# Another order for every engine's round in a pipelined delta-rule attention stage

### What does this kernel compute?

```python
h = rmsnorm(x, norm1_w[l])
q, k, v = (silu(h @ W).reshape(..., H, DK) for W in (Wq, Wk, Wv)); q, k = l2norm(q), l2norm(k)
beta = sigmoid(h @ Wb) * 2.0
# for each of the 4 steps: S = S + beta * k (v - S k)^T;  o = S q
o = rmsnorm(o, onorm_w)
x = x + o @ Wo
h = rmsnorm(x, norm2_w[l])
g, y = split(h @ Wg, 2)                 # 2 x 352 columns
x = x + silu(g) * y @ Wd
# after both layers: x = rmsnorm(x, final_norm_w)
```

### What was edited?

The work is the same; the lists of four engines are put in another order. On TensorE the three gate matmuls stand between the three turns (transposes), and the projection comes last but one. VectorE adds the MLP's sum right after the sum of squares, puts the three k.k products between the root's instructions, scales the outputs right after the root, and takes the query sums and solve steps later. ScalarE scales the rows of x first, takes the copies between the gates' silus, and squares x of item r-1 in the middle of the projection. GpSimd takes the norm factors before the weighted values.

```diff
@@ -1468,6 +1468,18 @@
                 nc.vector.wait_ge(D5["osq_ready"], m + 1)
                 link(nc.vector.tensor_reduce(mso, osq.rearrange("p (t h k) -> p t h k", t=C, k=DK), AX_X, ALU.add))
 
+            def mark(ins):
+                chain_at["dve"] += 1
+                ins.then_inc(dve_chain, 1)
+                return chain_at["dve"]
+
+            def key_product(n, s_):
+                if item(n):
+                    k = qkv[n % 2][:, :, P:2 * P]
+                    m = C - 1 - s_
+                    nc.vector.tensor_tensor(prod[:, KK_AT[s_]:KK_AT[s_] + m], k[:, s_ + 1:],
+                                            k[:, s_:s_ + 1].to_broadcast([P, m, P]), ALU.mult)
+
             def head_factors(n):
 
                 m = n - 1
@@ -1480,7 +1492,20 @@
                     nc.vector.tensor_scalar(epsq[n % 2], ss[:, :, 0, :], 1e-6, 1e-12, ALU.mult, ALU.add)
                     last = nc.vector.tensor_scalar(ssk, ss[:, :, 1, :], 1e-6, None, ALU.add)
                 link(last)
-                dve_rsqrt(root[:, lo:hi], root_in[:, lo:hi], root_tmp[:, lo:hi])
+                y, v, t = root[:, lo:hi], root_in[:, lo:hi], root_tmp[:, lo:hi]
+                at = mark(nc.vector.tensor_scalar(t.bitcast(I32), v.bitcast(I32), 1, None, ALU.logical_shift_right))
+                key_product(n, 0)
+                nc.vector.wait_ge(dve_chain, at)
+                at = mark(nc.vector.tensor_scalar(y.bitcast(I32), t.bitcast(I32), -1.0, RSQRT_MAGIC, ALU.mult, ALU.add))
+                key_product(n, 1)
+                nc.vector.wait_ge(dve_chain, at)
+                for k in range(3):
+                    at = mark(nc.vector.scalar_tensor_tensor(out=t, in0=y, scalar=-0.5, in1=y, op0=ALU.mult, op1=ALU.mult))
+                    if k == 0:
+                        key_product(n, 2)
+                    nc.vector.wait_ge(dve_chain, at)
+                    link(nc.vector.tensor_tensor(t, t, v, ALU.mult))
+                    link(nc.vector.scalar_tensor_tensor(out=y, in0=t, scalar=1.5, in1=y, op0=ALU.add, op1=ALU.mult))
                 if item(n):
                     nc.vector.scalar_tensor_tensor(out=hkf, in0=th[:, n % 2], scalar=1.0, in1=rk, op0=ALU.add,
                                                    op1=ALU.mult).then_inc(D5["h_ready"], 1)
@@ -1499,14 +1524,10 @@
                 nc.vector.tensor_reduce(coef[:, n % 2, 6:16], hk(prod[:, 6:16]), AX_X, ALU.add
                                         ).then_inc(D5["coef_ready"], 1)
 
+            def key_sums(n):
+                link(nc.vector.tensor_reduce(coef[:, n % 2, 0:6], hk(prod[:, 0:6]), AX_X, ALU.add))
+
             def key_coefs(n):
-                k = qkv[n % 2][:, :, P:2 * P]
-                for s_ in range(C - 1):
-                    m = C - 1 - s_
-                    last = nc.vector.tensor_tensor(prod[:, KK_AT[s_]:KK_AT[s_] + m], k[:, s_ + 1:],
-                                                   k[:, s_:s_ + 1].to_broadcast([P, m, P]), ALU.mult)
-                link(last)
-                link(nc.vector.tensor_reduce(coef[:, n % 2, 0:6], hk(prod[:, 0:6]), AX_X, ALU.add))
                 nc.vector.wait_ge(D5["h_ready"], 2 * n + 2)
                 for s_ in range(C - 1):
                     a = coef[:, n % 2, KK_AT[s_]:KK_AT[s_] + C - 1 - s_]
@@ -1566,38 +1587,36 @@
             for r in ROUNDS:
                 if item(r):
                     sum_squares(r)
+                if item(r - 3):
+                    nc.vector.wait_ge(D5["wd_done"], r - 2)
+                    add_psum(r - 3, 2)
                 if item(r - 1):
                     sum_outputs(r - 1)
                 if item(r) or item(r - 1):
                     head_factors(r)
-                if item(r - 3):
-                    nc.vector.wait_ge(D5["wd_done"], r - 2)
-                    add_psum(r - 3, 2)
-                if item(r):
-                    query_coefs(r)
                 if item(r - 1):
                     scale_outputs(r - 1)
+                if item(r - 2):
+                    gated(r - 2, 0)
                 if item(r):
+                    key_sums(r)
                     key_factors(r)
+                    query_coefs(r)
                     key_coefs(r)
-                    solve(r, 0)
                 if item(r - 1):
                     nc.vector.wait_ge(D5["wo_done"], r)
                     add_psum(r - 1, 1)
                 if item(r):
-                    solve(r, 1)
-                if item(r - 2):
-                    gated(r - 2, 0)
-                if item(r):
-                    solve(r, 2)
+                    solve(r, 0)
                 if item(r - 2):
                     gated(r - 2, 1)
+                    gated(r - 2, 2)
                 if item(r):
+                    solve(r, 1)
+                    solve(r, 2)
                     late_outputs(r)
                 if item(r - 3, LAST):
                     finish(r - 3)
-                if item(r - 2):
-                    gated(r - 2, 2)
             for c in range(C):
                 norm_aggr(c)
 
@@ -1622,6 +1641,9 @@
 
                     nc.scalar.wait_ge(D5["step_ready"], (C - 1) * (n - 1))
                 for t in range(C):
+                    if t == 2 and item(n - 2):
+                        nc.scalar.wait_ge(D5["u_ready"], u_at("out", n - 2))
+                        squares("x", n - 2)
                     nc.scalar.wait_ge(D5["qkv_done"], C * n + t + 1)
                     src = bank[4 + t % 2]
                     nc.scalar.activation(qkv[n % 2][:, t, :], src[:, 0:3 * P], ACT.Silu, scale=ssq[:, 0, t:t + 1])
@@ -1655,15 +1677,12 @@
                                      ACT.Silu).then_inc(D5["sg_ready"], 1)
 
             for r in ROUNDS:
+                if item(r - 2):
+                    scale_rows("x", r - 2, D5["xh2_ready"])
                 if item(r - 1):
                     square_outputs(r - 1)
                 if item(r - 2):
-                    scale_rows("x", r - 2, D5["xh2_ready"])
                     copy_cols(h2T, "x", r - 2, "r2w")
-                if item(r + 1):
-                    copy_cols(hT, "h", r + 1, "r1w")
-                if item(r - 1):
-                    copy_cols(oT, "o", r - 1, "onorm")
                 if item(r + 1):
                     nc.scalar.wait_ge(D5["u_ready"], rows_at(r + 1))
                     squares("h", r + 1)
@@ -1675,14 +1694,19 @@
                     squares("f", r - 3)
                 if item(r - 2):
                     silu(r - 2, 0)
+                if item(r + 1):
+                    copy_cols(hT, "h", r + 1, "r1w")
+                if item(r - 2):
                     silu(r - 2, 1)
+                if item(r - 1):
+                    copy_cols(oT, "o", r - 1, "onorm")
+                if item(r - 2):
+                    silu(r - 2, 2)
                 if item(r + 1):
                     project(r + 1)
-                if item(r - 1):
+                elif item(r - 1):
                     nc.scalar.wait_ge(D5["u_ready"], u_at("out", r - 1))
                     squares("x", r - 1)
-                if item(r - 2):
-                    silu(r - 2, 2)
 
         def delta_pool():
             def factors(what, n):
@@ -1718,10 +1742,6 @@
                 o = hk(XH5[:, :, n % JT, :])
                 part = hk(parts)
                 plink(nc.gpsimd.tensor_tensor(o, spread(n, KQ_AT[0], C), u[:, 0:1].to_broadcast([P, C, H, DK]), ALU.mult))
-                if item(n + 1):
-                    factors("h", n + 1)
-                if item(n - 3, LAST):
-                    factors("f", n - 3)
                 nc.gpsimd.wait_ge(D5["step_ready"], (C - 1) * n + 1)
                 plink(nc.gpsimd.tensor_tensor(part[:, 0:C - 1], spread(n, KQ_AT[1], C - 1),
                                               u[:, 1:2].to_broadcast([P, C - 1, H, DK]), ALU.mult))
@@ -1733,13 +1753,13 @@
             for r in ROUNDS:
                 if item(r):
                     query_products(r)
+                if item(r + 1):
+                    factors("h", r + 1)
+                if item(r - 3, LAST):
+                    factors("f", r - 3)
+                if item(r):
                     weighted_values(r)
                     outputs(r)
-                else:
-                    if item(r + 1):
-                        factors("h", r + 1)
-                    if item(r - 3, LAST):
-                        factors("f", r - 3)
                 if item(r - 1):
                     factors("x", r - 1)
 
@@ -1803,24 +1823,24 @@
             for r in ROUNDS:
                 if item(r - 2):
                     turn("x", r - 2)
+                    gated(r - 2, 0)
                 if item(r + 1):
                     turn("h", r + 1)
+                if item(r - 2):
+                    gated(r - 2, 1)
                 if item(r - 1):
                     turn("o", r - 1)
                 if item(r - 2):
-                    gated(r - 2, 0)
+                    gated(r - 2, 2)
                 if item(r - 1):
```

(3 more changed lines are left out.)

### Where does the old version spend its time?

One profiled execution on the slowest core, in us unless ns is written; L12 is line 12 of the kernel. 1 busy time (PEld: TensorE's weight loads), 2 busy tenths in 40 slices (PEclk: granted clock), 3 DMA queues, 4 the chain that ended last, 5 costly groups with the idle time before them and its releaser, 6 DMA issues.

```text
span 860.2 us, 11336 instructions
## 1 busy us (share of the span) xinstructions
PE 601.3 (70%) x3348; PEld 472.4 (55%) x3348; DVE 494.8 (58%) x1405; ACT 346.8 (40%) x952; POOL 328.6 (38%) x425
## 2 busy tenths in 40 slices
PE   5188887287881887870499983457777757479997
PEld 4177776244781777760366971234445435246697
DVE  5745333646557343336776355987777783477532
ACT  2034434144730444341367504345445533146750
POOL 3167766561421677664200014553444431250000
PEclk9999999559995899995699997567887787759999
DMA  7821111300062111114400000000000000130001
GB/s 207 254 85 54 52 45 44 107 1 0 28 204 90 44 54 50 45 43 153 146 1 1 1 1 0 1 1 0 1 0 1 0 0 1 35 112 1 1 1 50
DMA packets 41247, 41.21 MB, mean 48 GB/s; under 512 B 5123, under 2 KB 30372, under 8 KB 41188
## 3 DMA queue, kind: packets, MB, share of 16 engines
q1 hardware_dynamic: 36196, 30.25, 11.4%
q0 software_dynamic: 4992, 10.23, 3.9%
HBM read 30.11 MB, written 10.35 MB: 47 GB/s over the span
## 4 chain that ended last, share of the span: by engine, by line
PE 40%; DVE 24%; POOL 16%; issue 8%; DMA 6%; ACT 5%; DVEq 0%; SPq 0%; ACTq 0%; POOLq 0%
POOL expert_outs L488 7%; POOL arena L484 6%; DMA arena<-expert_rows,arena 4%; PE bank L1336 3%; PE bank L1267 3%; PE bank L1346 3%; PE bank L503 2%; PE bank L504 2%; PE bank L505 2%; PE bank L1789 2%; PE bank L1259 2%; PE bank L1790 2%; PE bank L561 2%; PE bank L1797 2%; PE bank L920 2%
## 5 line engine op out<-in xcount | busy, mean ns | idle before, releaser
L469 ACT ACTIVATE arena<-bank,arena 128x128 f32<-128x128 f32 x312 | 89.2, 368 | 157.8 <-PE bank L561 157.8
L484 POOL DMA_INDIRECT arena<-expert_rows,arena x78 | 77.4, 992 | 73.4 <-DVE arena L389 50.3
L488 POOL DMA_INDIRECT expert_outs<-arena x78 | 79.5, 1019 | 43.2 <-DVE arena L413 22.7
L561 PE MATMUL bank<-arena 128*128 128x128 f32 x624 | 88.7, 288 | 1.4 <-DVE arena L401 0.7
L571 PE MATMUL bank<-arena 128*128 x624 | 86.0, 283 | 0.0
L561 PEld LDWEIGHTS bank<-arena 128*128 128x128 f32 x624 | 80.4, 201 | 2.7 <-DVE arena L401 2.3
L401 DVE COPY arena<-arena 128x644 f32 x78 | 43.1, 553 | 64.3 <-DVE arena L413 52.7
L571 PEld LDWEIGHTS bank<-arena 128*128 128x128 f32 x624 | 78.6, 198 | 0.4
L255 POOL TENSOR_SCALAR rs<-mv 128x4 f32<-128x4 f32 x28 | 6.6, 235 | 167.9 <-DVE mv L239 167.9
L553 PE MATMUL bank<-ident,arena 128*128 128x128 f32 x78 | 25.7, 330 | 47.7 <-DMA arena<-expert_rows,arena 45.5
L413 DVE TENSOR_TENSOR arena<-bank,arena 128x128 f32<-128x128 f32 x78 | 22.7, 291 | 58.5 <-PE bank L571 58.0
(11 more groups left out here) (279 smaller groups left out, 1477.3 us busy)
## 6 DMA issues: line engine op xcount, KB each, us to landing
arena<-in_L_ffn_w_dram SPq DMA_DIRECT2D x56, 256.0 KB, 4.5
expert_rows<-XH SPq DMA_DIRECT2D x16, 256.0 KB, 5.0
arena<-expert_outs SPq DMA_DIRECT2D x8, 512.0 KB, 6.3
arena<-expert_rows,arena POOLq DMA_INDIRECT x78, 2.5
expert_outs<-arena POOLq DMA_INDIRECT x78, 2.3
X<-in_L_attn_x_dram SPq DMA_DIRECT2D x4, 256.0 KB, 3.3
arena<-in_L_ffn_b_dram SPq DMA_DIRECT2D x16, 64.0 KB, 5.2
wraw<-in_L_ffn_w_dram SPq DMA_DIRECT2D x4, 256.0 KB, 7.1
```

Of the source, the lines that this page charges most:

```text
L469: nc.scalar.activation(hf[:, j % 2, m * P:(m + 1) * P], bank[j % 2][:, m * P:(m + 1) * P], ACT.Gelu, bias=wcur[:, j % 3, CH + m:CH + m + 1 ...
L484: nc.gpsimd.indirect_dma_start(xg[:, j % 4, :], None, xrows[k], rows_of(j, rows_in)).then_inc(S[f"got{j % 4}"], 16)
L488: nc.gpsimd.indirect_dma_start(yrows[k], rows_of(j, rows_i), yo[:, j % 4, :], None).then_inc(S[f"put{j % 4}"], 16)
L561: ins = nc.tensor.matmul(bank[j % 2][:, m * P:(m + 1) * P], wcur[:, j % 3, m * P:(m + 1) * P], xgT[:, j % 2, :], start=True, stop=True)
```

### What were the times without the change?

| what | value |
|---|---|
| median of 3 runs | 856.1 us (852.24 to 856.6) |
| profiled execution | 862.02 us, span 860.2 us |
| mean granted TensorE clock | 0.854 |
| busy share of the span | PE 70%, PEld 55%, DVE 58%, ACT 40%, POOL 38% |
| 520 to 740 us, mean busy in 20 us | PE 13.09, DVE 14.45, ACT 8.95, POOL 7.82 us |
| granted clock in its stretches of 20 us | 0.53 to 0.91 |

### What happened to the run time?

Faster: a run takes 4.4% less time than it did.

The kernel now takes 816.49 us (median of 4 runs, 815.12 to 821.86), against 855.78 us for the kernel before: a ratio of 0.956, with an interval of 0.951 to 0.9611. The forecast was 836 us.

The account below looks back on a forecast made before the run. The prediction took a loop through all engines to bound the 24.1 us round; its terms summed to 3.0 us gained a round, 21 us over seven rounds, giving 836 us, range 820 to 852, with 0.87 for faster.

Parts of the forecast that it names:

- the sum for the round: Steady round: 2.4 + 0.3 - 1.5 + 1 + 2 - 1.2 = 3.0 us gained, 21 us a round instead of 24.1.
- a cost of 1.5 us: VectorE: the MLP's sum waits for the 4.6 us down projection, estimated at 1.5 us on the path with its own duration.
- the draining rounds: The filling and draining rounds of the stage were taken as unchanged.
- The count of seven full rounds: The gain of 3.0 us a round was taken over seven full rounds, 21 us.
- Bound by a loop through all engines: The stage's 24.1 us round is bound by a loop through VectorE, TensorE and ScalarE, not by one engine.
- The squares of x inside the projection: ScalarE squaring x inside the projection gives 1.2 us of the round's gain back.
- Small instructions leaving GpSimd's products: Small VectorE instructions leave GpSimd's 3.33 us of products and should shrink by about 1 us.
- Scaling ahead of the query sums: VectorE: scaling first takes 1.4 us off the path to the turn of o; key products put about 1.1 us on it.
- Gates between the turns: TensorE: the gates no longer all stand behind the turn of o, worth some 2 us at the half clock.

### Why was the prediction wrong in size?

The direction was right and the gain half of the real one: about 20 us forecast, 39 us measured. The main cause of the measured outcome is that VectorE's idle time in a full round fell from 5.8 us (24.0 us, 18.2 busy) to 1.0 us (18.8 us, 17.8 busy), while its work stayed. Its wait of 3.85 us for the third gate's silu is gone, and its wait for the output projection fell from 1.5 to 0.37 us. VectorE's own list now bounds the full rounds: with 1.48 us of unused sums added to it, every round grew by 1.23 us and the kernel took 828.4 us instead of 816.5.

What failed was the sum for the round, 3.0 us gained where 5.2 were measured, with a cost of 1.5 us that was mostly for a wait that isn't there, and the draining rounds, which were taken as unchanged and gave 9.5 us. The count of seven full rounds was one too many: the first two stretches between sums of squares are still filling, and took 15.7 and 18.2 us before, 17.5 and 17.0 us after. By the prediction's own 3.0 us, six rounds would have given 18 us and not 21.

- **"Bound by a loop through all engines": right for the kernel before, wrong for the kernel after.** The prediction added up gains and losses on that loop and took their sum for the new round, 21 us. Once the loop is shorter than the list of the busiest engine, further terms count nothing, neither gains nor costs. The round could have been put between 18.2 us, VectorE's busy time in the trace before, and 24 us; what had to be asked was which of VectorE's waits (3.85 us for the third gate's silu, 1.5 us for the output projection) had other VectorE work to cover them in the new order. The first is covered whole, the second but for 0.37 us.
- **A cost of 1.5 us for the MLP's sum, its own duration and a wait for the down projection: the term that was most too large.** The wait is zero, and the sum itself takes 0.6 us. The 24 matmuls were taken at 4.6 us from a stretch in which the granted clock was 0.63; now they take 2.94 us, at 1.00, and start 5.1 us ahead of the sum of squares (609.58 and 614.65), not about 2 us as forecast; they are over at 612.5, and the MLP's sum begins at 615.8. The worry itself was real: with only the third gate put back behind the projection, this wait was 3.5 to 4.5 us a round and the kernel took 852.6 us.
- **The squares of x inside the projection, 1.2 us given back: wrong.** They take 1.3 us of ScalarE (608.46 to 609.75), but the squares of q and k now end 2.6 us before VectorE asks for them.
- **Small instructions leaving GpSimd's products, 1 us gained: half of the story.** The gain came and was larger: the three 32-column instructions ahead of the root went from 0.68, 0.75 and 0.42 us to 0.19, 0.17 and 0.17, and the one that makes the key factors from 1.05 to 0.19. It was given back at the end of the list, where one instruction of 128 columns now takes 1.25 us instead of 0.29 and two of 256 columns 1.1 us instead of 0.43, each beside a GpSimd instruction that had begun before it (two beside the products, one beside the addition to the outputs). VectorE's busy time fell by 0.4 us in all. The Trainium skill, "SBUF — State Buffer", section "SBUF: two separate sides", says that a VectorE instruction with two SBUF inputs and a GpSimd instruction that reads SBUF want the same port pair, which the first of them holds for its whole instruction while the other waits. The trace agrees: the three stretched instructions, two additions and a subtraction, have two SBUF inputs, and each ended 0.15 to 0.3 us after the GpSimd instruction that it had met.
- **Scaling ahead of the query sums, 1.4 us gained less 1.1 us for the key products: the cost was too large.** With the query sums back ahead of the scaling the kernel took 826.1 us, 1.4 us more a round. They do not only delay the turn of the outputs; behind it they are the work that covers the 3.7 us trip to the output projection. The key products cost the path about 0.6 us: the root took 3.0 us before and takes 3.6 us with all three in its gaps.
- **Gates between the turns, 2 us: too small.** With all gates behind the turns again a round took 22.4 us, 3.6 more, and the kernel 837.4 us. Part of this can be the clock, 0.78 to 0.84 in those rounds.
- **The draining rounds unchanged: wrong by about 10 us.** From the last sum of squares to the next stage it took 70.1 us and takes 55.4, 14.7 less, of which one full round explains 5.2. The final norm (2.7 us, 704.14 to 706.84) stood ahead of the third gate's product on VectorE, with 4.4 to 5.5 us of down projection at a granted clock of 0.50 to 0.63 behind that. The chain of the last two draining rounds shows both, first the down projections of before, then those of after:

```profile
723.28 5.49 PE bank L1797 x24
...
738.81 4.59 PE bank L1797 x24
```

```profile
682.52 2.94 PE bank L1817 x24
...
693.50 2.96 PE bank L1817 x24
```

They are 4.2 us shorter, at a granted clock of 1.00, and the final norm no longer stands on the chain in these two rounds, some 5.4 us. That is about the 9.5 us; it is a reading of the traces, and no run tested the division. Moving the third gate ahead in the old kernel shortened this stretch by 3.3 us though its full round was longer.

The parts don't add up, and must not be added: put back one at a time, they cost 1.4 (query sums), 2.9 (MLP's sum behind the root, 21.7 us a round on average), 3.6 (gates) and 4.4 us (third gate) a round, together 12.3 us, more than twice the 5.2 us that the whole change gives. Each alone re-opens a wait that the others keep closed. The other way round, the third gate moved ahead in the old order gave nothing: 859.5 us, 1.7 us more a round. It pushed the projection back, and VectorE's wait for the silu turned into waits for the squares of q and k and for another gate's silu, 5.9 us idle a round as before. The 1.7 us are VectorE's busy time: its sum of squares followed the squares at once, and the small instructions behind it ran beside GpSimd's products, one of 32 columns at 1.27 us instead of 0.75, two of 64 columns at 0.87 and 0.65 us instead of 0.2.

The clock is a part of the gain that was not taken apart. The granted clock rose from 0.79 to between 0.91 and 1.0 of full speed in the full rounds, and TensorE's busy time fell from 18.0 to 14.6 to 16.1 us for the same instructions. The time of the round doesn't follow it as long as VectorE's list covers TensorE: rounds at 0.91 and at 1.0 both took 18.8 us. TensorE's slack is small: at 0.91 its first two gates ended just as the scaled outputs were ready. Where TensorE is on the path, the round does follow the clock: with the MLP's sum behind the root, rounds of the same work took 20.15 us at 0.92 and 23.02 us at 0.78, and VectorE's wait for the output projection was 0.21 and 3.10 us. The mean clock of a round doesn't settle it, for two more rounds at 0.92 took 21.8 us: their low stretch fell on the way to the output projection. What the key products between the root's instructions are worth alone wasn't tried.

### What carries over to other kernels?

In a pipeline of ordered lists, compute the round from both ends: the busy time of the fullest list is the floor, and each wait of that list ends either at the arrival of what it waits for or at the list's own pace, whichever is later. Place the longest independent work of that engine right behind the instruction that sends others on a trip, and check each trip separately, because slack of one trip is none of another's. Look also at what the other engines do beside an instruction in its new place: the same instruction of 32 columns took 0.17, 0.75 or 1.27 us. Don't judge such a reorder by trying its parts alone: here the one part that was tried alone made the kernel 0.5% slower, and the whole 4.4% faster.

### What was not expected of the hardware?

Two successive rounds with the same instructions differed by 2.9 us (20.15 and 23.02 us), with a granted clock of 0.92 and 0.78, in the kernel with the MLP's sum behind the root, in which VectorE waits for the output projection. Two further rounds of 21.8 us had the same mean clock as the one of 20.15 us, with the low clock in another place of the round. In the kernel after, whose last four full rounds between sums of squares alternate between clocks of 0.91 and 1.0, each of them took 18.8 us within 0.02 us.

In the kernel before with the third gate moved ahead, a VectorE instruction on 32 float columns with one tensor as input (TENSOR_SCALAR) took 1.27 us beside GpSimd's products. In the kernel after, where GpSimd runs nothing beside it, it took 0.17 us.
